# Two-layer transformer block on eight cores: biases spread by a TensorE product, last keys moved straight into group 0's stack, loads issued by GpSimd, score pieces of group 0 first

## The chip, the cores and the metric

The kernel runs on the 8 cores of one Trainium2 chip, all with the same program and with different data. Each core has five engines with queues of their own: PE (TensorE, matrix products), DVE (VectorE), ACT (ScalarE), POOL (GpSimd) and SP (SyncE, which here only issues DMAs). The metric is the device time in microseconds (us) of the slowest core. A core's span runs from its first to its last instruction.

## The reference

Two layers over x of shape (2, 1024, 512), cut to what is computed:

```python
xn = layernorm(x)
# layer 0: 16x16 attention inside each token (dims by dims), and a feed-forward with a routed LoRA
q, k, v = (einsum('bse,edh->bsdh', xn, W) + b for W, b in ((Wq, bq), (Wk, bk), (Wv, bv)))   # q: 32 heads, k, v: 8
attn = softmax(einsum('bsdh,bseh->bsde', q, repeat(k)) / 4); a0 = einsum('bsde,bseh->bsdh', attn, repeat(v))
scores = xn @ gate_w.T + gate_b; r = argmax(scores)           # rank 8, 16, 32 or 64
f0 = xn @ W.T + b + (xn @ A[:r].T) @ B[:, :r].T
x = x + a0 + f0
xn = layernorm(x)
# layer 1: causal attention over 1024 tokens, 32 heads of 16, with rope; and top-2 of 4 LoRA experts
q, k, v = rope(xn @ wq), rope(xn @ wk), xn @ wv
a1 = softmax(causal(q @ k.T / 4)) @ v @ wo
f1 = sum(gate[e] * (xn @ A[e].T @ B[e].T) * 4 for e in top2(xn @ Wr.T))
return x + a1 + f1
```

## The kernel before

A core holds all 1024 tokens of one batch entry in eight tiles of 128 and answers for two of them (tiles 0 and 4, `OWN`). Layer 0 is worked out tile by tile, `step(t)` for t = 0 to 7, and the second layer's projections of tile t - 2 and its rope, transposes and three-way bfloat16 splits (`JOBS`: the keys of eight tiles, the queries of two, 10 jobs; the last are q4, k5, k6, k7) run inside the same steps. Each engine's instructions stand in the order in which the code issues them, and semaphores set the order between engines. Nothing is planned at run time.

The weights come as float32 and are split into a high and a low part. ScalarE writes the high part (`high_of`, L945) and a copy into PSUM (L944), VectorE subtracts (`low_of`, L1344). For the keys' weight ScalarE does this ahead of `step(0)`. In `step(0)` ScalarE begins with the copy of the rank columns' transpose (`mid_t`, L972). TensorE needs that copy for the LoRA product (L671) and before it can transpose the next tile (`turn1`). It waits for the LoRA weights (`lb0_in`) ahead of the feed-forward product of tile 0. VectorE's `step(1)` begins with `sums(0)` (L1138). The biases are broadcast over 128 partitions by one DMA (L323).

Each job's three parts go through DRAM. SP writes them (`write_parts`, L353) in the order of `JOBS`, and loads them back in stacks of 96 rows, group by group (4 heads in a group, 8 groups): `load_queries` (L364) and `load_keys` (L371), three DMAs each. After q4's parts SP loads the second query tile of groups 0 and 1, and it does so after the write of k5, ahead of that of k6. After k7's parts it loads the second half of the keys of groups 0 and 1. GpSimd finishes its arithmetic and fills four rows of ones (`ones_row`, L467).

Layer 1's attention needs, for a group u, twelve score pieces (`S`, L726 on TensorE, 128 queries by 512 keys) whose row maxima VectorE takes (`row_max`, L1385 and L1387), then the shift: `shift` on VectorE, a transpose on TensorE (L732), `shift_copy` on VectorE (L1403), and a DMA from GpSimd that puts two more rows under the stack's queries (`shift_rows`, L529, one DMA a row). Then come the group's eight `X` steps (L754, L760: 98-row products), exponentials on ScalarE (L1072) and the weighted sums (`PV`, L774). `attention_plan` writes this order out: `EARLY` pieces before everything else, `START` events after them, then an event from the rest every so often between the `X` steps, so that all are given by X step 52 of 64:

```python
ahead = [("S", u, n) for qt in range(NQT) for u in range(FIRST) for n in range(qt * HG, (qt + 1) * HG)][:EARLY]
queue = [("S", u, n) for u in range(GROUPS) for n in range(len(PIECES)) if ("S", u, n) not in ahead]
# ... a SHIFT behind the last piece of each group
EARLY, START = FIRST * HG + 2 * HG, 10
```

So 24 pieces run early: the first query tile of groups 0 to 3, and the second of groups 0 and 1. Thirteen of them are issued before, between and right behind the products of the last projections, where the transposes of the keys wait. Score pieces use three PSUM banks in turn (`S_RING`): TensorE may write the next but two only when VectorE has read. VectorE does five row maxima ahead of the rope of k7 and the rest behind it (`EARLY_AT`).

Of the kernel before, what the change touches and what calls it, by code (L numbers as in the profile page):

```python
# [18 lines left out]
ALU = mybir.AluOpType  # L19
# [95 lines left out]
def attention_plan():  # L115
    ahead = [("S", u, n) for qt in range(NQT) for u in range(FIRST) for n in range(qt * HG, (qt + 1) * HG)][:EARLY]
# [36 lines left out]
EARLY, START = FIRST * HG + 2 * HG, 10  # L153
# [14 lines left out]
SECOND_EARLY = 2  # L168

def build(nc, x_d, wq0_d, w0r_d, biases_d, wff_d, lb0_d, wq_d, wk_d, wv_d, wo_d, w1m_d, lb1_d,  # L170
          cos_d, sin_d, mask_d, out_d):
    ctx = ExitStack()
    with ctx:
# [70 lines left out]
        with nc.sbuf_tensor("probs", [P, P_RING, HG, QS], F32) as probs:  # L244
            pass
        wq_p = [sb("wq_hi", [P, CH, EMB], F32R), sb("wq_lo", [P, CH, EMB], F32R)]
# [44 lines left out]
        names = """memz consts bias_in lb0_in wk_in wv_in wq_in wo_in tab_in stair_in  # L291
# [18 lines left out]
        shift_in = [sem(f"shift_in{n}") for n in range(NSTK)]  # L310

# [3 lines left out]


        @block.sync
        def _(sp):
            sp.dma_start(xs[:, 0, :], x_t[0]).then_inc(x_in[0], 16)
            for c in range(CH):  # L320
                sp.dma_start(raws[0][:, c, :], wq0_d[c * P:(c + 1) * P]).then_inc(w0_in[c], 16)
                sp.dma_start(raw0[:, c, NQ:], w0r_d[c * P:(c + 1) * P]).then_inc(w0_in[c], 16)
            sp.dma_start(biases[:, NQ:], biases_d.partition_broadcast(P)).then_inc(S["bias_in"], 16)  # L323
# [32 lines left out]
            def of_group(parts, u):  # L356

                return parts[u % 2, u // 2].rearrange("m (d h) s -> (m d) h s", h=HG)

            def load_queries(u, q0, q1, done):  # L360

                at = 0
                for n in range(NPARTS, 0, -1):
                    sp.dma_start(q_stk[u % NSTK][at:at + n * HD, :, q0:q1],  # L364
                                 of_group(qparts_d, u)[0:n * HD, :, q0:q1]).then_inc(done, 16)
                    at += n * HD

            def load_keys(u, k0, k1, done):
                at = 0
                for n in range(NPARTS, 0, -1):  # L370
                    sp.dma_start(k_stk[u % NSTK][at:at + n * HD, :, k0:k1],  # L371
                                 of_group(kparts_d, u)[(NPARTS - n) * HD:, :, k0:k1]).then_inc(done, 16)
                    at += n * HD

            def load_whole(u):
# [3 lines left out]
                load_queries(u, 0, QS, first_in[u % NSTK])  # L379
                load_keys(u, 0, SEQ, first_in[u % NSTK])  # L380

            def written(*jobs):
# [1146 lines left out]
```

## Time and profile before

| | |
|---|---|
| median of 3 runs | 274.75 us (272.55 to 277.82) |
| the profiled execution, its own time | 272.85 us |
| its span, slowest core (core 7) | 270.9 us |
| spans of the other cores | 265.4 to 270.7 us |
| busy share on core 7: PE, DVE, ACT, POOL | 85%, 74%, 47%, 44% |
| mean granted TensorE clock on core 7 | 0.931 |

The profile is a trace of one execution. A row of the timeline has the start and the duration in us, the engine, the line of the kernel, the operation, output and inputs, the count of merged instructions (xN), and in brackets the engine's idle time before it with what released it. SPq and POOLq are the queues that issue DMAs. DMA rows of the chain are transfers.

### The profile page before, as it was taken

How to read it: one execution, taken by the hardware profiler on the slowest of the kernel's cores; microseconds unless marked ns; L12 is line 12 of the kernel's file. 1: busy time of each engine (PE TensorE's matmuls, PEld its weight loads, DVE VectorE, ACT ScalarE, POOL GpSimd, SP SyncE). 2: the span in 40 equal slices, each digit the busy share in tenths (PEclk: the TensorE clock that was granted, in tenths of full speed). 3: DMA queues.
4: the chain of work that ended last, by engine and by line, in shares of the span. 5: the costliest groups of instructions: out<-in, count | busy, mean ns of one | idle time of the engine just before them, and what ended most of it. 6: DMA issues, size and time to landing. Idle time of an engine off the chain costs nothing.

```text
span 270.9 us, 4762 instructions; the slowest of 8 cores (265.4 to 270.9 us)
## 1 busy us (share of the span) xinstructions
PE 230.7 (85%) x1629; PEld 154.7 (57%) x1629; DVE 200.5 (74%) x492; ACT 128.5 (47%) x239; POOL 120.5 (44%) x119
## 2 busy tenths in 40 slices
PE   0656986999989999999886996449999899999974
PEld 0344764777767878788564751015656566666542
DVE  2666499899999998879899289674788988883101
ACT  3477256843646454531524541005587655766320
POOL 4027374795577889988313800012317512313000
PEclk9987699999999999999999899555999999999997
DMA  7996047400102202022266035624997530000002
GB/s 167 284 299 199 0 134 181 148 8 1 40 20 59 58 2 58 0 66 69 57 122 155 2 87 124 135 66 87 199 224 142 105 50 4 0 3 3 0 2 77
DMA packets 32613, 23.30 MB, mean 86 GB/s; under 512 B 23501, under 2 KB 27085, under 8 KB 32206
## 3 DMA queue, kind: packets, MB, share of 16 engines
q1 hardware_dynamic: 32078, 22.97, 35.5%
q8 instruction: 13, 0.21, 0.4%
q14 instruction: 10, 0.08, 0.1%
q0 software_dynamic: 512, 0.03, 0.1%
HBM read 18.50 MB, written 4.46 MB: 85 GB/s over the span
## 4 chain that ended last, share of the span: by engine, by line
PE 57%; DVE 19%; DMA 10%; issue 5%; ACT 3%; POOL 3%; SPq 2%; DVEq 0%; POOLq 0%; ACTq 0%
PE ps L564 20%; PE ps L774 8%; PE ps L754 7%; PE ps L726 7%; PE ps L570 4%; DMA raws<-in_wk 4%; DVE ps L1150 3%; DMA raw<-in_w0r 2%; PE ps L576 2%; PE ps L671 2%; DVE ps L1168 2%; PE ps L814 2%; DMA k_stk<-kparts 2%; DVE stat L1109 1%; PE ps L760 1%
## 5 line engine op out<-in xcount | busy, mean ns | idle before, releaser
L1072 ACT ACTIVATE probs<-ps 128x1024 f32<-128x1024 f32 (+3 forms) x64 | 43.6, 710 | 49.7 <-PE ps L754 36.3
L1385 DVE CUSTOM_DVE_ANT_0 masked<-ps,stair 128x512 bf16<-128x512 f32 x64 | 41.5, 687 | 12.3 <-PE ps L726 11.9
L726 PE MATMUL ps<-k_stk,q_stk 96*128 96x512 bf16 x96 | 37.5, 423 | 5.8 <-DMA k_stk<-kparts 2.9
L488 POOL TENSOR_TENSOR prod_av<-pe,qkv 128x1024 f32<-128x1024 f32 x15 | 35.7, 2395 | 10.3 <-ACT pe L963 10.3
L477 POOL TENSOR_TENSOR prod_qk<-qkv 128x1024 f32<-128x1024 f32 x16 | 37.9, 2380 | 4.3 <-DVE ps L1168 3.2
L754 PE MATMUL ps<-q_stk,k_stk 98*128 98x256 bf16 (+5 forms) x256 | 31.9, 241 | 2.3 <-DMA q_stk<-shift_t 2.3
L754 PEld LDWEIGHTS ps<-q_stk,k_stk 98*128 98x128 bf16 x256 | 20.6, 100 | 12.9 <-DMA q_stk<-shift_t 3.2
L542 POOL TENSOR_SCALAR_AFFINE_SELECT probs<-probs 128x512 f32<-128x512 f32 x16 | 10.2, 638 | 39.6 <-ACT probs L1072 39.6
L448 POOL TENSOR_TENSOR rstd<-vare,neg_half 128x1 f32<-128x1 f32 x16 | 8.8, 550 | 40.1 <-DVE vare L1114 37.6
L529 POOL DMA_DIRECT2D q_stk<-shift_t x16 | 8.5, 535 | 38.0 <-DVE shift_t L1403 38.0
L774 PE MATMUL ps<-probs,vpad 128*32 128x256 f32 (+5 forms) x512 | 24.4, 311 | 0.0
L1387 DVE TENSOR_REDUCE pmx<-ps 128x1 f32<-128x512 f32 x32 | 20.4, 682 | 4.9 <-PE ps L726 4.9
L938 ACT CAST part<-ps 128x512 bf16<-128x512 f32 x30 | 17.5, 585 | 13.0 <-PE ps L576 6.5
L570 PE MATMUL ps<-ident,xn 128*128 128x128 f32 x64 | 11.3, 306 | 12.5 <-ACT xn L928 9.3
L726 PEld LDWEIGHTS ps<-k_stk,q_stk 96*128 96x128 bf16 x96 | 8.8, 101 | 21.1 <-issue 6.6
L1168 DVE TENSOR_REDUCE ps<-prod_qk 128x128 f32<-128x1024 f32 x16 | 19.4, 1210 | 1.9 <-POOL prod_qk L477 1.9
L1150 DVE TENSOR_REDUCE ps<-prod_av 128x64 f32<-128x1024 f32 x16 | 19.1, 1217 | 0.1
L760 PE MATMUL ps<-identb,stair 128*128 128x88 bf16 x96 | 17.9, 207 | 0.0
L570 PEld LDWEIGHTS ps<-ident,xn 128*128 128x128 f32 x64 | 8.1, 153 | 16.5 <-issue 10.4
L564 PE MATMUL ps<-wff_hi,xn_hi 128*128 128x512 f32 x32 | 14.8, 462 | 2.9 <-DMA lb<-in_lb 2.9
L928 ACT ACTIVATE xn<-xs,nmr,rstd 128x512 f32<-128x512 f32 x16 | 13.1, 816 | 8.8 <-POOL nmr L450 8.8
L774 PEld LDWEIGHTS ps<-probs,vpad 128*32 128x32 f32 x512 | 12.4, 110 | 6.4 <-issue 1.4
(170 smaller groups left out, 526.3 us busy)
## 6 DMA issues: line engine op xcount, KB each, us to landing
kparts<-part SPq DMA_DIRECT2D x16, 192.0 KB, 3.4
xs<-in_x SPq DMA_DIRECT2D x8, 256.0 KB, 5.3
k_stk<-kparts SPq DMA_DIRECT2D x8, 192.0 KB, 3.4
k_stk<-kparts SPq DMA_DIRECT2D x12, 128.0 KB, 4.1
k_stk<-kparts SPq DMA_DIRECT2D x4, 384.0 KB, 5.9
raws<-in_wq SPq DMA_DIRECT2D x4, 256.0 KB, 4.8
raws<-in_wff SPq DMA_DIRECT2D x4, 256.0 KB, 9.3
raws<-in_wk SPq DMA_DIRECT2D x1, 1024.0 KB, 9.5
```

Of the source, the lines that this page charges most:

```text
L477: g.tensor_tensor(prod_qk[:, d:d + h], q[:, d:d + h].unsqueeze(2).broadcast_to([P, h, HD, HKV]), k.unsqueeze(1).broadcast_to([P, h, HD, HK ...
L488: g.tensor_tensor(prod_av[:, d:d + h], pe0[:, d:d + h].unsqueeze(2).broadcast_to([P, h, HKV, HD]), val.unsqueeze(1).broadcast_to([P, h, HK ...
L564: last = te.matmul(bank, xt[a][:, c, :], w[k][:, c, 0:n], start=(i == 0), stop=(stop and i == len(pairs) - 1))
L570: last = te.matmul(bank[:, c * P:(c + 1) * P], src[:, c * P:(c + 1) * P], ident[:, :], start=(c == 0), stop=(c == CH - 1), is_transpose=True)
L726: te.matmul(bank, q_stk[u % NSTK][0:KR, h, qt * P:(qt + 1) * P], k_stk[u % NSTK][0:KR, h, kh * HALF:(kh + 1) * HALF], start=True, stop=Tru ...
L754: last = te.matmul(view[:, b, j * 256 + q0:(j + 1) * 256], k_stk[slot][0:KR + 2, 2 * b + j, kb * P:(kb + 1) * P], q_stk[slot][0:KR + 2, 2 ...
L760: last = te.matmul(view[:, b].rearrange("p (j q) -> p j q", j=2)[:, :, q0:q1], stair[:, k0:k0 + P], identb[:, q0 - at:q1 - at].unsqueeze(1 ...
L774: last = te.matmul(po[j * OW:(j + 1) * OW, q0:QS], vpad[:, kb, (u * HG + j) * VW:(u * HG + j) * VW + OW], probs[:, n % P_RING, j, q0:QS], ...
L1072: sc.activation(probs[:, n % P_RING, :, q0:QS], src, ACT.Exp, scale=SM_SCALE).then_inc(S["x_read"], 1)
L1150: v.tensor_reduce(att_p[:, d:d + h], prod_av[:, d:d + h], AX.X, ALU.add).then_inc(S["att_r"], 1)
L1168: v.tensor_reduce(sc_p[:, d:d + h], prod_qk[:, d:d + h], AX.X, ALU.add).then_inc(S["sc_r"], 1)
L1385: v.tensor_tensor_reduce(masked[:, k % 2, :], src, stair[:, :], 1.0, -3.0e38, ALU.add, ALU.max, col).then_inc(S["s_read"], 1)
```

## The change

Seven things, in the order in which they act.

1. The biases come as one row of one partition, issued right after the first tile of x. Two products with a row of ones spread them over the partitions into PSUM; ScalarE copies 260 of the 772 columns from there, and VectorE sums the others from PSUM.
2. TensorE waits for the LoRA weights at the LoRA product of tile 0.
3. ScalarE splits the keys' weight inside `step(0)`, behind the exponentials of tile 0 and around `rank_columns(1)`; VectorE takes its four low parts at the end of its `step(0)`.
4. The last 128 keys of group 0 (job k7) go by six DMAs, one for each block of 16 rows in the stack, from the tile of the part to the stack, as soon as each part is ready, ahead of the write of k7 to DRAM.
5. GpSimd issues the loads of the second query tiles (groups 0 and 1, then the rows of ones, then the 384 other keys of group 0's second half, then the query tiles of groups 2 and 3).
6. Group 0's shift rows are one DMA from SP; SP then loads the keys of groups 2 and 3, the whole of group 4, and the output weight.
7. `EARLY` is 12: all eight pieces of group 0 that need the first half of the keys, and four of group 1. Group 0's `SHIFT` stands behind one more piece. The plan's remaining queue has 82 events, not 70, in the same 52 X steps.

The diff, cut to its core:

```diff
@@ attention_plan
-    ahead = [("S", u, n) for qt in range(NQT) for u in range(FIRST) for n in range(qt * HG, (qt + 1) * HG)][:EARLY]
+    ahead = ([("S", 0, n) for n in range(SECOND)] + [("S", 1, n) for n in range(HG)])[:EARLY]
...
-        queue.insert(min(at + (2 if u else 0), len(queue)), ("SHIFT", u))
+        queue.insert(min(at + (2 if u else 1), len(queue)), ("SHIFT", u))
...
-EARLY, START = FIRST * HG + 2 * HG, 10
+EARLY, START = SECOND + HG, 10
@@ sync
             sp.dma_start(xs[:, 0, :], x_t[0]).then_inc(x_in[0], 16)
+            sp.dma_start(bias_row, biases_d.unsqueeze(0)).then_inc(S["bias_in"], 16)
...
-            sp.dma_start(biases[:, NQ:], biases_d.partition_broadcast(P)).then_inc(S["bias_in"], 16)
...
+            def last_keys(n, k, blocks):
+
+                sp.wait_ge(S[("hi_r", "mid_r", "low_r")[k]], n + 1)
+                for b in blocks:
+                    sp.dma_start(k_stk[0][b * HD:(b + 1) * HD, :, (T - 1) * P:],
+                                 part[buffer_of(n)][0:GF, 0, place(n, k), :]).then_inc(k7_in, 16)
...
             for n in range(len(JOBS)):
+                if n == len(JOBS) - 1:
+                    last_keys(n, 0, (2, 4, 5))
+                    last_keys(n, 1, (1, 3))
+                    last_keys(n, 2, (0,))
                 write_parts(n)
...
-                elif n == JOBS.index((OWN[1], "q")) + 1:
-                    written(JOBS.index((OWN[1], "q")))
-                    for u in range(SECOND_EARLY):
-                        load_queries(u, P, QS, tile1_in[u])
-            written(*range(len(JOBS) - 3, len(JOBS)))
-            for u in range(SECOND_EARLY):
-                load_keys(u, HALF, SEQ, second_in[u])
-            for u in range(SECOND_EARLY, FIRST):
-                load_queries(u, P, QS, tile1_in[u])
+            written(sp, *range(len(JOBS) - 3, len(JOBS)))
+            load_keys(sp, 1, HALF, SEQ, second_in[1])
             for e in PLAN:
...
+                if e == ("SHIFT", 0):
+                    shift_rows(sp, 0)
+                    for u in range(2, FIRST):
+                        load_keys(sp, u, HALF, SEQ, second_in[u])
+                    for u in range(FIRST, NSTK):
+                        load_whole(u)
+                    sp.wait_ge(S["v_full"], T)
+                    sp.dma_start(wo_raw[:, :, :], wo_d.rearrange(rows, p=P)).then_inc(S["wo_in"], 16)
@@ shift_rows, now for either engine
-                for n in range(2):
-                    g.dma_start(q_stk[slot][KR + n:KR + n + 1, :, :].rearrange("p h s -> p (h s)"),
-                                shift_t[slot][n * HG * NQT:(n + 1) * HG * NQT, :]).then_inc(shift_in[slot], 16)
+            eng.dma_start(q_stk[slot][KR:KR + 2, :, :].rearrange("r h s -> r (h s)"), shift_t[slot][:, :]).then_inc(shift_in[slot] if u else shift0_in, 16)
@@ gpsimd
+            q4, k5, k6 = range(len(JOBS) - 4, len(JOBS) - 1)
+            written(pool, q4)
+            for u in range(2):
+                load_queries(g, u, P, QS, tile1_in[u])
             for n in range(1, NSTK):
                 ones_row(n)
...
+            written(pool, k5, k6)
+            load_keys(g, 0, HALF, SEQ - P, second_in[0])
+            for u in range(2, FIRST):
+                load_queries(g, u, P, QS, tile1_in[u])
@@ tensor
-                    pe.wait_ge(S["lb0_in"], 16)
...
                 pe.wait_ge(S["midt_r"], t + 1)
+                if t == 0:
+                    pe.wait_ge(S["lb0_in"], 16)
                 te.matmul(b_p2, mid_t[:, :], lb0[:, :], start=False, stop=True).then_inc(S["p2_full"], 1)
...
+            te.matmul(b_own, one_row, bias_row[:, n_bias:], start=True, stop=True)
+            te.matmul(b_p2[:, 0:n_bias], one_row, bias_row[:, 0:n_bias], start=True, stop=True).then_inc(S["bias_full"], 1)
...
                     pe.wait_ge(second_in[u], 16 * NPARTS)
+                    if u == 0:
+                        pe.wait_ge(k7_in, 16 * NT)
...
             early_pieces(2)
             sub_job(k7, 1)
-            early_pieces(2)
+            early_pieces(1)
...
-            early_pieces(EARLY - 13)
@@ scalar
                     exponentials0(t)
+                    if t == 0:
+                        act.wait_ge(wff_low, CH)
+                        act.wait_ge(S["wk_in"], 16)
+                        sc.copy(flat(high_ps), flat(raws[0][:, :, :]))
                     rank_columns(t + 1)
+                    if t == 0:
+                        sc.copy(flat(wk_p[0][:, :, :]), flat(raws[0][:, :, :])).then_inc(S["wk_r"], 1)
...
-            act.wait_ge(wff_low, CH)
-            high_of(raws[0], wk_p, "wk_r", "wk_in", 16, high_ps)
@@ vector, step(0)
-                    low_of(t, 0)
                     scores0(t, 1)
...
-                    low_of(t, 1)
                     routing(t + 1)
                     stats(3, 1)
-                    low_of(t, 2)
-                    low_of(t, 3)
+                    for c in range(CH):
+                        low_of(t, c)
```

## Rows read from the trace of the kernel before

**Rows 1.** Stretch: busy PE, PEld, DVE, ACT, POOL (instructions), TensorE clock, DMA share, GB/s
```profile
13.00:25.00 12.00, 7.41 (x21) 4.93 (x20) 7.70 (x18) 9.11 (x16) 6.06 (x6) 0.86 0.99 285
```

**Rows 2.** Timeline, core 7, first 37 us: start, duration, engine, line, [idle before <-releaser]
```profile
18.52 0.79 PE L564 MATMUL ps<-wff_hi,xn_hi 128*128 128x512 f32 x1 [2.88 <-DMA lb<-in_lb]
...
22.78 0.27 PE L651 MATMUL ps<-ident,midm 128*65 128x128 f32 x1
...
23.43 1.89 ACT L945 CAST wk_hi<-raws 128x2048 fp32r<-128x2048 f32 x1
...
25.23 0.25 ACT L972 COPY mid_t<-ps 65x128 f32<-65x128 f32 x1
...
32.91 0.42 DVE L1119 TENSOR_TENSOR qkv<-ps,biases 128x256 f32<-128x256 f32 x1 [3.18 <-PE ps L564]
...
34.27 0.60 ACT L919 ACTIVATE midm<-ps,rmask 128x8 f32<-128x8 f32 x3
...
35.08 1.27 DVE L1344 TENSOR_TENSOR wk_lo<-raws,ps 128x512 fp32r<-128x512 f32 x2
...
36.28 0.41 DVE L1138 TENSOR_REDUCE sm<-pe 128x16 f32<-128x256 f32 x1
```

**Rows 3.** Timeline, core 1, the instruction that answers to the last one above
```profile
33.28 0.41 DVE L1138 TENSOR_REDUCE sm<-pe 128x16 f32<-128x256 f32 x1
```

**Rows 4.** Timeline, core 7, 145 to 164 us: SP, GpSimd and ScalarE around the last keys
```profile
145.53 1.26 SPq L353 DMA_DIRECT2D qparts<-part  x2
...
147.50 7.64 POOL L467 MEMSET k_stk<- 2x2048 f32 x4 [0.29 <-POOL nmr L450]
...
156.23 5.57 SPq L364 DMA_DIRECT2D q_stk<-qparts  x6
...
158.46 0.59 ACT L938 CAST part<-ps 128x512 bf16<-128x512 f32 x1 [1.03 <-PE ps L576]
...
163.01 0.59 ACT L938 CAST part<-ps 128x512 bf16<-128x512 f32 x1 [0.48 <-PE ps L576]
```

**Rows 5.** Chain that ended last: start, duration; the write of the last keys
```profile
164.24 3.49 DMA kparts<-part
```

**Rows 6.** Timeline, core 7, 166 to 183 us: from the last keys to attention
```profile
166.69 4.87 DVE L1387 TENSOR_REDUCE pmx<-ps 128x1 f32<-128x512 f32 x8
...
167.81 3.71 SPq L371 DMA_DIRECT2D k_stk<-kparts  x6
...
173.35 2.01 PE L726 MATMUL ps<-k_stk,q_stk 96*128 96x512 bf16 x4 [2.92 <-DMA k_stk<-kparts]
...
177.50 0.21 DVE L1403 COPY shift_t<-ps 16x128 bf16<-16x128 bf16 x1 [0.37 <-PE ps L732]
...
182.42 1.04 PE L754 MATMUL ps<-q_stk,k_stk 98*128 98x256 bf16 x4 [2.34 <-DMA q_stk<-shift_t]
```

**Rows 7.** Page, costliest groups: GpSimd DMA issues, busy us and mean ns
```profile
L529 POOL DMA_DIRECT2D q_stk<-shift_t x16 | 8.5, 535 | 38.0 <-DVE shift_t L1403 38.0
```

**Rows 8.** DMA view: queue, packets, MB; issues, KB each, us to landing
```profile
q0 software_dynamic: 512, 0.03, 0.1%
...
q_stk<-shift_t POOLq DMA_DIRECT2D x16, 2.0 KB, 2.9
...
biases<-in_biases SPq DMA_DIRECT2D x1, 386.0 KB, 7.9
```

**Rows 9.** Busy by engine between two divisions of attention (one group each)
```profile
207.62:217.27 9.65, 8.93 (x122) 5.40 (x121) 8.50 (x25) 5.54 (x9) 4.92 (x7) 1.00 0.70 128
...
217.27:226.15 8.88, 8.81 (x122) 5.30 (x121) 7.61 (x25) 5.54 (x9) 2.30 (x4) 1.00 0.19 30
```

**Rows 10.** The same view for line 726 alone: score pieces in one group
```profile
217.27:226.15 8.88, 3.67 (x11) 0.89 (x10) 1.00 0.19 30
```

**Rows 11.** Timeline, TensorE: two score pieces, and the next instruction
```profile
227.81 0.60 PE L726 MATMUL ps<-k_stk,q_stk 96*128 96x512 bf16 x2
...
228.25 0.24 PE L754 MATMUL ps<-q_stk,k_stk 98*128 98x86 bf16 x2
```

More of the change, by code:

```diff
@@ L245, in build @@
             pass
+        n_bias = 2 * NQ + NG0
+        with nc.sbuf_tensor("bias_rows", [P, n_bias + EMB + P], F32) as bias_rows:
+            bias_row, one_row = bias_rows[0:1, 0:n_bias + EMB], bias_rows[0:1, n_bias + EMB:]
         wq_p = [sb("wq_hi", [P, CH, EMB], F32R), sb("wq_lo", [P, CH, EMB], F32R)]
@@ L314, in build, with of_group, load_queries, load_keys @@
         block = ctx.enter_context(nc.Block())
+        def of_group(parts, u):
+            return parts[u % 2, u // 2].rearrange("m (d h) s -> (m d) h s", h=HG)
+        def load_queries(eng, u, q0, q1, done):
+            at = 0
+            for n in range(NPARTS, 0, -1):
+                eng.dma_start(q_stk[u % NSTK][at:at + n * HD, :, q0:q1],
+                              of_group(qparts_d, u)[0:n * HD, :, q0:q1]).then_inc(done, 16)
+                at += n * HD
+        def load_keys(eng, u, k0, k1, done):
+            at = 0
+            for n in range(NPARTS, 0, -1):
+                eng.dma_start(k_stk[u % NSTK][at:at + n * HD, :, k0:k1],
+                              of_group(kparts_d, u)[(NPARTS - n) * HD:, :, k0:k1]).then_inc(done, 16)
+                at += n * HD
+        def shift_rows(eng, u):
+            slot = u % NSTK
+            eng.wait_ge(S["s_read"], S_AT[("SHIFT", u)] + 1)
+            eng.dma_start(q_stk[slot][KR:KR + 2, :, :].rearrange("r h s -> r (h s)"), shift_t[slot][:, :]).then_inc(shift_in[slot] if u else shift0_in, 16)
+        def shift_landed(eng, u):
+            if u == 0:
+                eng.wait_ge(shift0_in, 16)
+            else:
+                eng.wait_ge(shift_in[u % NSTK], (u // NSTK + (u % NSTK > 0)) * 16)
+        def written(eng, *jobs):
+            for n in jobs:
+                eng.wait_ge(parts_out[buffer_of(n)], parts_written(n))
         @block.sync
@@ L354, in write_parts @@
                                  part[buffer_of(n)][half * GF:(half + 1) * GF].rearrange("r c m s -> r (c m) s")).then_inc(parts_out[buffer_of(n)], 16)
[L356 to L373, printed above, removed]
             def load_whole(u):
@@ L743, in scores @@
                 if kb == 0:
[L744 removed]
+                    shift_landed(pe, u)
                     if u < NSTK:
@@ L1022, in _ @@
             normal(0, 1)
+            act.wait_ge(S["bias_full"], 1)
+            sc.copy(biases[:, NQ:3 * NQ + NG0], b_p2[:, 0:n_bias]).then_inc(S["bias_r"], 1)
             for c in range(CH):
@@ L1401, in shift_copy @@
                 dve.wait_ge(S["s_full"], k + 1)
-                after(dve, shift_in[u % NSTK], u // NSTK * 32)
+                if u >= NSTK:
+                    shift_landed(dve, u - NSTK)
                 v.tensor_copy(shift_t[u % NSTK][:, :], ps[:, s_bank(k), :].bitcast(BF16)[0:2 * HG * NQT, 0:P]).then_inc(S["s_read"], 1)
```

44 lines of the change are left out of this document (16 added, 28 removed).

## The prediction

> **What bounds the kernel now.** I read the spans of the cores first, then the busy time by stage, then the chain of work that ended last, and last the timeline around each place that the diff touches. The slowest core is core 7. Three stretches matter, and they behave differently.
>
> In the first 36 us nothing is saturated for long. The data arrive at 285 GB/s, TensorE is granted 0.86 of its clock from 13 to 25 us, which means that a part of it runs at the lower level of 1.2 GHz [rows 1]. TensorE first waits 2.88 us for the LoRA weights, then its rank-column transpose ends at 23.05 us, but ScalarE copies that result out only at 25.23 us, because the second half of the keys' weight split (1.89 us, and a copy of the same size before it) stands ahead of it [rows 2]. Step 1 of VectorE (its first instruction is the sum at L1138) begins at 36.28 us on core 7 and at 33.28 us on core 1 [rows 2, 3]; from there VectorE has work without long gaps, so a later or earlier L1138 is passed on.
>
> Around 145 to 182 us the last keys set the pace. Their low part is ready at 163.60 us; the write to DRAM lands at 167.73 us, the load for group 0 is issued from 167.81 us, and TensorE goes on at 173.35 us [rows 4 to 6]. Attention (first product of L754) begins at 182.42 us [rows 6].
>
> From there to the end TensorE is the bound: in the group from 217.27 to 226.15 us it is busy 8.81 of 8.88 us, with VectorE at 7.61 us close behind [rows 9]. A change there is worth what it adds to TensorE, as long as VectorE does not overtake it.
>
> **The start: biases, LoRA wait, keys' weight.** Broadcasting the biases moved 386 KB [rows 8]; at 285 GB/s [rows 1] that is 1.35 us less ahead of the feed-forward weights. The row that replaces it is issued ahead of the first weights and costs one SP issue, about 0.6 us by the pair of 1.26 us [rows 4], on the weights' side. I keep a net gain of 0.45 us for the feed-forward product of tile 0. The two products that spread the biases, and the ScalarE copy, fall before the first weights are split and I cost them at nothing; were that cover gone they would add at most about 2 us, two products of the size of the LoRA ones. The LoRA wait moved to its product is worth little by itself: the feed-forward product still waits for each chunk of its low weights, so its end hardly moves.
>
> The move of the split takes away the copy's delay, 25.23 - 23.05 = 2.2 us. With the 0.45 us the first instruction of routing of tile 1 (L1119) moves from 32.91 to about 30.3 us. But the four low parts of the keys' weight on VectorE, 0.64 us each by the pair of 1.27 us [rows 2], all wait now for the second ScalarE copy, and that one stands behind the rank columns, which end 34.88 - 32.91 = 2.0 us after routing begins [rows 2]. So: 30.3 + 2.0 + 1.9 (the copy) + 2.6 (four low parts) = 36.8 us for L1138, against 36.28 us now. At the lower clock the gain is used up on VectorE and ScalarE, +0.5 us. At the higher clock the transpose, the LoRA product and the projection between take half their time, some 3 us less, and L1138 comes out near 33.9 us, -2.4 us. Which of the two holds? Core 1, whose step 1 begins 3.0 us earlier [rows 3], shows what the last core gains when TensorE isn't left waiting. The change closes two of the gaps, so I take -1.5 us, with the bounds -2.4 and +0.5.
>
> **The last keys.** The six loads of queries that held SP from 156.23 to 161.80 us go to GpSimd. SP can then write the second last keys when their low part is ready, at 159.05 us [rows 4], so after 1.26 us of issue and 3.5 us of landing less one issue they are there near 163.2 us. The last keys come straight from their tile: the last of six loads is issued after 163.60 us behind those of the middle part, about 165.1 us, and lands 2.9 us later [rows 8], near 168.2 us.
>
> GpSimd's new queue, in order: wait for the query parts (written from 145.53 us, there at about 149.7 us), six query loads, four memsets of 7.64 us together [rows 4], three key loads. Its cost of an issue of this shape isn't in the trace. Shown are 16 issues of 2 KB, 0.535 us each on GpSimd's queue [rows 7], together 512 packets or 32 each [rows 8]; the new loads have 64, 128 or 192 rows, 128 in the mean. Below: 0.5 us each, if packets cost nothing. Above: four times that, 2.1 us, if they cost everything. I take 0.9 us, nearer the lower, since on SP an issue of these shapes costs 3.71/6 = 0.6 us [rows 6] against 0.63 us for the writes, whose rows are more. Then: 149.7 + 5.4 + 7.64 = 162.7 us, a wait to 163.2 us, three issues to 165.9 us. On SP three such loads end their issue at 169.7 us and TensorE goes on 3.7 us later [rows 6]; so the second half of group 0 is there at 169.6 us, and the direct path (168.2 us) isn't the last any more. Bounds: 163.2 + 1.5 + 3.7 = 168.4 us and 149.7 + 12.6 + 7.6 + 6.3 + 3.7 = 179.9 us. The first query load also gates a score product inside the keys' projection of the last tile, which ran at about 156 us; at 0.9 us an issue it lands at 149.7 + 2.7 + 3 = 155.4 us and hides; at 2.1 us TensorE would stand there some 3 us.
>
> The Trainium skill, page DMA: Bandwidth & Descriptors, section "Rules for kernel authors", says that spreading transfers over issuing engines brings no bandwidth and saves only issue time. The trace agrees so far as it goes: what SP loses here is issue time, 5.57 us for six loads [rows 4]. The same page ("Latency and other measured facts") puts the first byte of a GpSimd transfer at 1 us against 0.6 us; by that estimate the keys would land 0.4 us later than above.
>
> From the first of these products to attention it takes now 182.42 - 173.35 = 9.07 us, of which 182.42 - 177.71 = 4.71 us lie between the shift's copy and attention [rows 6]. One SP issue (0.63) and a landing of 2.9 us [rows 4, 8] make 3.5 us of it, but one more row maximum (4.87/8 = 0.61 us [rows 6]) stands ahead of the copy: 9.07 - 1.2 + 0.6 = 8.5 us. Attention begins at 169.6 + 8.5 = 178.1 us instead of 182.42: -4.3 us, bounds -5.5 and +6.
>
> **What is given back.** Twelve score pieces less are done ahead of attention (34 before, 22 after, counting the START ones). They were free there, under the wait for the keys. Now 75 instead of 63 lie in attention, in the same 52 steps, 11.5 in a group instead of 9.7. On TensorE a piece costs 0.22 us, 0.44 us for two [rows 11], so 12 x 0.22 = 2.6 us, of which some run at the lower clock, 0.2 us more. On VectorE a group costs 7.61 us with 11 pieces [rows 9, 10]; 0.54 pieces more make 7.94 us, or more if the 1.27 us idle there were all part of a wait; a group of TensorE takes 8.88 + 0.54 x 0.22 = 9.0 us. The two come near each other, with three banks between them; I add 1.0 us for waits, bounds 0 and 6. Sum +3.8 us.
>
> **Sum.** -1.5 - 4.3 + 3.8 = -2.0 us. The profiled execution took 272.85 us, span 270.9 and 1.95 us around it, so 270.85 us; the median shown is 274.75 us, 1.9 us above it, and on that scale I predict 272.7 us.
>
> **Rivals.** All times on the median's scale.
> (a) Faster: TensorE stays at the higher clock early, an issue on GpSimd costs 0.5 us, VectorE stays hidden: -2.4 - 5.5 + 2.6 = -5.3, 269.4 us. For it speaks that core 1 has the early time already; against it that VectorE and GpSimd must both fit.
> (b) Slower: GpSimd's issues are paid by the row. At 2.1 us each the keys arrive at 179.9 us, attention begins 6 us later than now: -1.5 + 6 + 3.8 = +8.3, 283.0 us. The kernel becomes slower than now once attention begins less than 2.3 us earlier, that is keys after 171.6 us, from 0.5 + 0.6 = 1.1 us an issue on; over 2% slower from 1.7 us on. Against it speaks SP's flat cost.
> (c) VectorE becomes attention's bound. One group with the same 11 pieces took 9.65 us [rows 9], 0.77 us more than its neighbour; were that so in all 6.5 groups, +5 in place of +1.0: -2.0 + 4.0 = +2.0, 276.7 us, and up to 279 us with the further half piece a group at 0.61 us.
> (d) The direct keys do nothing, because GpSimd's three loads land last anyway. That is part of the forecast: it gives 1.4 us less than the direct path alone would.
>
> **Chances.** The forecast 0.46, with its own range 270.3 to 275.5 us; (a) 0.25, (b) 0.14, (c) 0.11, the rest 0.04. Two per cent, 5.5 us, is about what a measurement of this kernel can tell from no change. Faster by more (under 269.3 us): half of (a), the lower edge of the forecast and the rest, 0.22. Slower by more (over 280.2 us): (b) and the edge of (c), 0.16. Within: 0.62. The range 267.8 to 279.5 us takes in (a) and (c) and leaves out (b) and the outer edge of (a).
>
> **What would show it.** In the changed profile: L1138 of step 1 between 33.9 and 36.8 us on the last core; the GpSimd issues of queries and keys at 0.5 to 1.0 us each; the first score product on the second half of group 0 near 169.6 us, with GpSimd's load as its releaser and not the direct keys; attention's first product near 178 us; then groups of about 9.1 us with TensorE at 95% or more. Wrong it would be if those issues take over 1.1 us, if TensorE waits on query loads inside the last keys' projection, or if TensorE shows idle before score pieces that VectorE released.

## The result and the profile after

| | before | after |
|---|---|---|
| median of 18 runs each, us | 274.11 | 275.85 |
| lowest to highest, us | 270.79 to 277.82 | 274.11 to 276.94 |
| profiled execution, us | 272.85 | 276.26 |

The ratio of after to before is 1.0079, with a 95% interval of 1.0055 to 1.0104: slower by some 2.2 us, where 2.0 us faster was forecast. In the profiled execution of before, cores 4 to 7 had a lower clock and a longer span than cores 0 to 3, so below the later stretches of before are taken from cores 0 to 3, or from the run with the early part alone, which has the same attention.

The slowest core of after is core 3, with a span of 274.5 us. Its timeline, the rows of four engines put in order of time (columns as in [rows 2]):

```profile
163.02 1.64 POOL L334 DMA_DIRECT2D k_stk<-kparts  x3 [2.94 <-DMA kparts<-part]
...
168.15 2.67 PE L751 MATMUL ps<-k_stk,q_stk 96*128 96x512 bf16 x5 [6.00 <-DMA k_stk<-kparts]
...
173.42 3.74 SPq L334 DMA_DIRECT2D k_stk<-kparts  x6
...
174.80 1.06 PE L779 MATMUL ps<-q_stk,k_stk 98*128 98x256 bf16 x4
...
177.20 1.49 SPq L327 DMA_DIRECT2D q_stk<-qparts  x3
178.74 1.34 SPq L334 DMA_DIRECT2D k_stk<-kparts  x3
180.12 0.42 SPq L435 DMA_DIRECT2D wo_raw<-in_wo  x1
180.79 0.22 PE L757 MATMUL ps<-identb,nshift 128*16 128x128 bf16 x1
181.08 0.21 DVE L1433 COPY shift_t<-ps 16x128 bf16<-16x128 bf16 x1 [0.33 <-PE ps L757]
181.59 0.59 POOL L342 DMA_DIRECT2D q_stk<-shift_t  x1 [3.87 <-DVE shift_t L1433]
...
190.38 1.03 PE L779 MATMUL ps<-q_stk,k_stk 98*128 98x256 bf16 x4 [4.93 <-DMA q_stk<-shift_t]
```

Up to 174.80 us all is at or ahead of the forecast: GpSimd issues a load in 0.55 us, the first piece on group 0's second half (168.15) is released by its keys, and attention begins at 174.80, against 179.26 on the same core of before ([rows 6], at 182.42, is core 7). Then group 1's first X, which is free to go at 185.45, stands until 190.38 for the two shift rows of its group. They were copied out at 181.08 and issued at 181.59, behind the keys of groups 2 and 3, group 4's stack and the output weight, which SP had issued from 173.42 on. The DMA view of the same core for that stretch (KB each, us from issue to landing):

```profile
wo_raw<-in_wo SPq DMA_DIRECT2D x1, 1024.0 KB, 12.6
...
q_stk<-shift_t POOLq DMA_DIRECT2D x1, 4.0 KB, 8.8
```

4 KB take 8.8 us, where the shift rows of before took 2.9 us in the median [rows 8]. That median hides that late rows were there before too. Core 1 of before, group 2's rows in the DMA view, and then, in the timeline, group 2's shift and its first X:

```profile
q_stk<-shift_t POOLq DMA_DIRECT2D x2, 2.0 KB, 7.7
```
```profile
187.83 0.22 PE L732 MATMUL ps<-identb,nshift 128*16 128x128 bf16 x1
...
197.93 0.61 PE L754 MATMUL ps<-q_stk,k_stk 98*128 98x256 bf16 x4 [0.22 <-DMA q_stk<-shift_t]
```

They took 7.7 us beside loads issued by SP, and cost a wait of 0.22 us, because the shift stood 9.9 us ahead of its X. In after group 1's shift (180.79) stands 4.7 us ahead of the time at which its X is free to go, and TensorE waits on every core, 2.6 to 5.4 us (4.3 in the mean), at group 1's first X. The clock falls behind the wait; the windows of core 3 (columns as in [rows 1]):

```profile
186.00:190.00 4.00, 0.00 (x0) 0.00 (x0) 0.33 (x2) 0.00 (x0) 0.00 (x0) 0.93 1.11 315
190.00:194.00 4.00, 3.62 (x29) 2.18 (x30) 1.31 (x4) 1.72 (x2) 0.64 (x1) 0.50 0.79 153
194.00:198.00 4.00, 4.00 (x34) 2.28 (x32) 2.50 (x9) 2.22 (x4) 0.00 (x0) 0.72 0.02 6
```

The granted clock is 0.50 (1.2 GHz, the lower of its two levels) in the four microseconds behind it and 0.72 (both levels) in the next four, where it was 1.00 from 182 to 186 us; that is 4 x 0.50 + 4 x 0.28 = 3.1 us of full speed lost on top of the 4.93 us. So attention's early start is gone by the end of group 0: in the mean of the cores the first division stands at 196.0 us, and at 195.3 us in the run with the early part alone (e4 below). On core 3 the last one follows 266.34 - 174.80 = 91.5 us behind attention's first X (timeline, VectorE):

```profile
198.03 0.21 DVE L1442 RECIPROCAL rsum<-ps 128x8 f32<-128x8 f32 x1 [0.99 <-PE ps L807]
...
266.34 0.21 DVE L1442 RECIPROCAL rsum<-ps 128x8 f32<-128x8 f32 x1 [6.98 <-PE ps L807]
```

### The profile page after: what moved, and what is told of

Read it like the earlier page. It is cut to its first block, busy times and chain, and to the rows that moved or that the text cites. A ratio compares the mean times of both kernels' runs of the same rounds, so it can differ in the third digit from the quotient of the medians.

```text
span 274.5 us, 4768 instructions; the slowest of 8 cores (267.2 to 274.5 us)
## 1 busy us (share of the span) xinstructions
PE 234.6 (85%) x1633; PEld 157.3 (57%) x1633; DVE 201.0 (73%) x492; ACT 128.9 (47%) x240; POOL 124.6 (45%) x126
## 4 chain that ended last, share of the span: by engine, by line
PE 56%; DVE 21%; DMA 9%; issue 6%; SPq 3%; ACT 3%; POOL 1%; DVEq 0%; ACTq 0%; POOLq 0%
PE ps L582 21%; PE ps L751 7%; PE ps L799 7%; PE ps L779 7%; DMA q_stk<-shift_t 3%; PE ps L588 3%; DVE ps L1180 3%; DMA raw<-in_w0r 3%; DVE ps L1198 2%; PE ps L594 2%; PE ps L839 2%; DVE stat L1139 2%; DMA kparts<-part 2%; PE ps L690 2%; DMA k_stk<-kparts 1%
## 5 line engine op out<-in xcount | busy, mean ns | idle before, releaser
L1414 DVE CUSTOM_DVE_ANT_0 masked<-ps,stair 128x512 bf16<-128x512 f32 x64 | 42.1, 688 | 20.7 <-PE ps L751 20.0
L779 PE MATMUL ps<-q_stk,k_stk 98*128 98x256 bf16 (+5 forms) x256 | 33.4, 248 | 4.9 <-DMA q_stk<-shift_t 4.9
L779 PEld LDWEIGHTS ps<-q_stk,k_stk 98*128 98x128 bf16 x256 | 21.5, 104 | 18.2 <-DMA q_stk<-shift_t 5.6
L582 PE MATMUL ps<-wff_hi,xn_hi 128*128 128x512 f32 x32 | 15.4, 482 | 2.4 <-DVE wff_lo L1399 2.1
L1139 DVE BATCH_NORM_STATS2 stat<-xs 128x6 f32<-128x512 f32 x16 | 11.0, 689 | 4.5 <-DMA xs<-in_x 4.2
L582 PE MATMUL ps<-w_lo,xn_hi 128*128 128x452 f32 x32 | 14.1, 441 | 0.0
L582 PE MATMUL ps<-wff_lo,xn_hi 128*128 128x512 f32 x32 | 14.0, 439 | 0.0
```

The lines of the kernel that those rows point to most:

```text
L582: last = te.matmul(bank, xt[a][:, c, :], w[k][:, c, 0:n], start=(i == 0), stop=(stop and i == len(pairs) - 1))
L779: last = te.matmul(view[:, b, j * 256 + q0:(j + 1) * 256], k_stk[slot][0:KR + 2, 2 * b + j, kb * P:(kb + 1) * P], q_stk[slot][0:KR + 2, 2 ...
L1414: v.tensor_tensor_reduce(masked[:, k % 2, :], src, stair[:, :], 1.0, -3.0e38, ALU.add, ALU.max, col).then_inc(S["s_read"], 1)
```

## The experiments

Three theories stood after this. **T1:** the big loads that SP now issues at group 0's shift are ahead of group 1's rows on the DMA engines. **T2:** group 1's shift itself stands too close to the X step that needs it. **T3:** the twelve pieces that moved into the groups, and VectorE's share of them, set the end, and the wait only shows it. The table has for each run its ratio to before, and from the timelines of all eight cores (before: four) the mean start of attention's first X, and the mean time from there to the last division, in us. Each profile is of one execution; that of e9 took 266.44 us, where its median is 268.56.

| run | ratio, 95% interval | first X | first X to last division |
|---|---|---|---|
| before, cores 0 to 3 | 1 | 177.9 | 80.9 |
| after | 1.0079 (1.0055 to 1.0104) | 173.9 | 89.6 |
| e1, loads behind group 1's copy | 1.0046 (1.0015 to 1.0077) | 173.6 | 88.8 |
| e2, wo alone behind it | 1.0059 (1.0025 to 1.0093) | 174.2 | 88.9 |
| e3, e1 with 24 pieces | 0.9747 (0.9707 to 0.9787) | 174.8 | 80.4 |
| e4, early part alone | 0.9938 (0.9904 to 0.9971) | 179.4 | 81.0 |
| e5, rows ahead of loads | 0.9991 (0.9954 to 1.0027) | 171.9 | 85.4 |
| e6, 24 pieces alone | 0.9799 (0.9743 to 0.9855) | 174.6 | 80.2 |
| e7, e6 without direct keys | 0.9928 (0.9890 to 0.9965) | 178.7 | 80.6 |
| e8, e6 with SP's loads | 0.9965 (0.9929 to 1.0000) | 179.2 | 80.4 |
| e9, e5 with wo first | 0.9857 (0.9819 to 0.9895) | 172.1 | 82.1 |
| e10, e9 with GpSimd's rows | 1.0006 (0.9978 to 1.0033) | 173.5 | 86.1 |
| e11, e6 with START 7 | 0.9909 (0.9878 to 0.9940) | 174.3 | 84.5 |
| e12, e9 with 16 pieces | 0.9859 (0.9811 to 0.9907) | 176.3 | 82.0 |

### e1 and e2: the loads held back

```diff
                 if e == ("SHIFT", 0):
                     shift_rows(sp, 0)
                     for u in range(2, FIRST):
                         load_keys(sp, u, HALF, SEQ, second_in[u])
+                elif e == ("SHIFT", 1):
+                    sp.wait_ge(S["s_read"], S_AT[e] + 1)
                     for u in range(FIRST, NSTK):
                         load_whole(u)
                     sp.wait_ge(S["v_full"], T)
                     sp.dma_start(wo_raw[:, :, :], wo_d.rearrange(rows, p=P)).then_inc(S["wo_in"], 16)
```

e2 has the two new lines behind `load_whole(u)`, so that only wo is held. (Group 4's stack is six transfers; the twelve of the expectation take in the keys of groups 2 and 3.)

> The changed kernel with one thing put back: SyncE issues group 4's stack and the 1 MB of wo only once group 1's shift copy has been read, as before the change (keys of groups 2 and 3 still go out at group 0's shift). T1, the loads ahead of the shift rows: group 1's 4 KB of shift rows land within about 3 us of their issue (8.8 us in the changed kernel's profile), the 2.6 to 5.4 us that each core waits at group 1's first X go to under 0.5 us, the TensorE clock of 0.50 just after that wait is gone, and the time falls by 5 to 7 us, to 269 to 271 us, below the kernel before. T2, the shift itself stands too late in the plan: the copy is at the same place, so with a landing of 3 us a wait of 0 to 1 us stays and little is won after it; the time falls by 1 to 2 us. T3, the twelve score pieces that are no longer done ahead set the end: group 1's X start earlier but wait for pieces later, and the time stays within 1 us of the changed kernel's 275.9 us.

> As the run before, but only the 1 MB of wo is held back behind group 1's shift copy; group 4's stack still goes out at group 0's shift. T1 with wo as the cause: the shift rows land in 3 to 4 us and the time is that of the run before within 0.5 us. T1 with the amount of bytes ahead as the cause, whatever they are: group 4's stack is 12 of the 13 transfers ahead, its bytes are about as many as wo's, so half of the wait stays (1 to 3 us) and the time lies between the two. T2 and T3: no difference to the changed kernel above 1 us.

Neither came near T1's 269 to 271 us: 274.33 and 274.06 us. In e2 group 1 still waits, with group 4's stack alone in front (core 1):

```profile
190.63 1.04 PE L781 MATMUL ps<-q_stk,k_stk 98*128 98x256 bf16 x4 [3.92 <-DMA q_stk<-shift_t]
```

In e1 group 1's rows land in time, and the wait has moved on by one group. Its core 0, the DMA view around the rows of groups 1 and 2, and then the timeline:

```profile
q_stk<-shift_t POOLq DMA_DIRECT2D x1, 4.0 KB, 3.3
...
q_stk<-shift_t POOLq DMA_DIRECT2D x1, 4.0 KB, 10.1
```
```profile
191.10 0.59 POOL L342 DMA_DIRECT2D q_stk<-shift_t  x1 [3.57 <-DVE shift_t L1435]
...
201.20 1.04 PE L781 MATMUL ps<-q_stk,k_stk 98*128 98x256 bf16 x4 [4.76 <-DMA q_stk<-shift_t]
```

The first division comes 6.7 us earlier than in after (189.3 against 196.0 in the mean), the second only 0.5 us (205.5 against 206.0). Holding the loads only chooses the group that waits. By the times alone this looked like T3; the rows show a moved wait.

### e3 and e6: the old order of the pieces

```diff
-    ahead = ([("S", 0, n) for n in range(SECOND)] + [("S", 1, n) for n in range(HG)])[:EARLY]
+    ahead = [("S", u, n) for qt in range(NQT) for u in range(FIRST) for n in range(qt * HG, (qt + 1) * HG)][:EARLY]
...
-        queue.insert(min(at + (2 if u else 1), len(queue)), ("SHIFT", u))
+        queue.insert(min(at + (2 if u else 0), len(queue)), ("SHIFT", u))
...
-EARLY, START = SECOND + HG, 10
+EARLY, START = FIRST * HG + 2 * HG, 10
```

e6 is after with this alone (and the early pieces issued at the places of before); e3 has the held loads of e1 too.

> The first run's kernel (both loads held back) with the order of the score pieces of before: 24 pieces ahead over four groups instead of 12 over two, group 0's shift at its old place. T3, the twelve pieces and VectorE's share set the end: attention starts later by the 4 to 7 us that the new order had won, but the pieces inside the groups are fewer, first to last division takes 64 us instead of 68, and the time is equal to or below that of the first run. T1: the start that is won counts, so this kernel is slower than the first run by 1 to 4 us and close to the kernel before (within 1 us).

> The changed kernel with only the order of the score pieces undone (24 pieces ahead over four groups); group 4's stack and wo still go out at group 0's shift. With both the old order and the loads held the time was 0.975 of the kernel before. If the order alone is what cost the gain, because it leaves group 1's shift only 6 us ahead of the time where its rows are needed and makes 12 pieces dearer, this is 0.975 too (266 to 267 us), and the rows may land 8 us after their issue without a wait. If the early loads cost by themselves, it stands between: 268 to 271 us.

266.14 and 266.46 us, 2.5% and 2.0% faster than before. The order of the pieces alone turns the change from a loss into a gain, with the loads where the change puts them; the intervals of e3 and e6 overlap, so holding them as well is not shown to add anything. e3 came out 8 us below e1, so T1's expectation had the sign wrong; T3's had it right, but for a reason that e9 takes away below. And attention starts no later for its twelve more pieces ahead than 0.7 us in the mean (174.6 against 173.9): they lie under TensorE's wait for the keys, 6.00 us of it in after at 168.15. Core 0 of e6:

```profile
175.37 0.28 PE L757 MATMUL ps<-identb,nshift 128*16 128x128 bf16 x1
...
184.46 0.61 PE L779 MATMUL ps<-q_stk,k_stk 98*128 98x256 bf16 x4
```

Group 1's shift comes 1.4 us behind attention's first X (173.95) and 9.1 us ahead of group 1's first; in after 6.0 us behind and 4.7 us ahead (180.79 to 185.45). Its rows take 2.7 to 7.4 us to land on the cores of e6, and no X waits for them.

### e4: the early part alone

The kernel before with parts 1 to 3 of the change.

> The kernel before with the early part of the change alone: biases spread by a product, the LoRA wait at its product, the keys' weight split after the first router scores. The prediction gave it -1.5 us (bounds -2.4 to +0.5). The profiles of before and after put the first sum at 36.83 and 35.88 us on their latest cores: -0.9 us, if what follows keeps it. If the loads of the keys' weight and the stages behind it set the end instead, 0; if the bias rows ahead of the first weights cost more than they give, up to +0.5.

0.9938, that is -1.7 us (interval -2.6 to -0.8), which has the forecast -1.5 us inside. The profiles do not show the way: VectorE's sum at the start of step 1 (L1138 of before) begins at 33.3 to 35.2 us on cores 0 to 3 of before and at 34.3 to 35.4 us on the eight cores of e4, and attention's first X is no earlier in the table. Single executions of before lie up to 7 us apart, so one profile of each cannot show 1.7 us.

### e5, e9, e10, e12: the change's order, with the waits taken out

e5 puts every group's rows on SP's queue ahead of the big loads, e9 also wo ahead of group 4's stack:

```diff
-                    for u in range(FIRST, NSTK):
-                        load_whole(u)
-                    sp.wait_ge(S["v_full"], T)
-                    sp.dma_start(wo_raw[:, :, :], wo_d.rearrange(rows, p=P)).then_inc(S["wo_in"], 16)
-                elif e[0] == "X" and e[2] == T - 1 and e[1] + NSTK < GROUPS:
-                    load_whole(e[1] + NSTK)
+                elif e[0] == "SHIFT":
+                    shift_rows(sp, e[1])
+                    if e[1] == 1:
+                        sp.wait_ge(S["v_full"], T)
+                        sp.dma_start(wo_raw[:, :, :], wo_d.rearrange(rows, p=P)).then_inc(S["wo_in"], 16)
+                        for u in range(FIRST, NSTK):
+                            load_whole(u)
+                    elif e[1] + NSTK - 2 < GROUPS:
+                        load_whole(e[1] + NSTK - 2)
...
-                if e[0] == "SHIFT" and e[1]:
-                    shift_rows(g, e[1])
```

With it the stacks of groups 5 to 7 go out at a shift too, and no longer behind a group's last X. e10 has `shift_landed(sp, e[1])` in place of `shift_rows(sp, e[1])`, and keeps GpSimd's two lines; e12 is e9 with all eight first pieces of groups 0 and 1 ahead (`EARLY` 16).

> The changed kernel with its 12 pieces ahead, but every group's shift rows go out on SyncE's queue ahead of the big loads: group 1's rows before group 4's stack and wo, group 2's before group 5's stack, and so on. In the run with the loads held behind group 1's copy the wait had only moved: on core 0 group 2's rows were issued at 191.10 and landed 10.1 us later, and TensorE waited 4.76 us at group 2's first X (201.20). T1, bytes ahead of the rows: both waits go, the first division stays where that run had it (186.6 to 191.0 us by core) and the stretch from first to last division takes the 67 us of the changed kernel's undisturbed groups instead of 72 to 75; the time falls to 268 to 270 us. T3, VectorE's pieces set the end: what is no longer waited for is waited for at a piece, the stretch stays at 71 us or more, and the time is 272 to 275 us.

> The run with every group's rows ahead of the big loads, with wo issued in front of group 4's stack instead of behind it. In that run no group's first X waited for its rows any more, but ScalarE waited 3.2 to 4.3 us for wo at the fifth block of group 1 and TensorE 2.3 to 3.4 us for ScalarE's exponentials behind it (194.40 us on core 2), so one wait had taken the other's place. T1, the 12 pieces cost in the groups about what the prediction gave them (+3.8 us) and the rest is waits for transfers: with wo about 5 us earlier the wait goes, the first two divisions stand 10.5 to 11.5 us apart instead of 11.0 to 15.2, the stretch from first to last division takes 67 to 68 us, and the time falls by 2 to 3 us, to 0.985 to 0.992 of the kernel before; what is left to the 0.980 of the 24 pieces is the pieces' price less what the shorter start wins. T3, VectorE sets the end: no gain, 0.999.

> As the run before, but GpSimd issues the shift rows again and SyncE issues a big load only once the rows of that group have landed. If the bytes ahead of the rows made them late, they land 2 to 3.5 us after GpSimd's issue with nothing in front, no first X waits, and the time is that of the run before within 1 us (the loads start some 3 us later, so a wait for wo of up to 1 us may come). If GpSimd's queue itself is what is late while SyncE's queue is in use, its rows take 5 us or more here too for group 2 (group 5's stack and wo are moving then), and group 1's first X waits again.

> The run with the rows and then wo ahead of the other loads (0.986), with 16 pieces ahead instead of 12: eight of group 0 and eight of group 1. The profiles give from attention's first X to the last division 82.1 us (mean of the cores) with 12 pieces ahead and no wait, and 80.2 us with 24: 0.16 us for a piece that moves into the groups. If that is what a piece costs, four pieces less in the groups win 0.6 us there; if TensorE still waits for the keys in front of attention (173.6 us at the latest), they cost nothing ahead, so 0.983 to 0.984. If they lengthen the line in front of the first X instead (0.54 us each), up to 1.5 us slower: 0.991. If the order with 24 is better for another reason (group 0's shift without the piece in front of it, group 1's shift further ahead), 0.978 to 0.980.

In e5 no first X waits, but 271.51 us is above T1's 268 to 270: ScalarE now waits for wo, and TensorE behind it. The waits of core 2, 184 to 206 us (us in total, times, longest):

```profile
ACT wo_hi L1118 <- DMA wo_raw<-in_wo: 4.3, 1, 4.3
...
PE ps L780 <- ACT probs L1103: 3.4, 1, 3.4
```

e9 takes this out too, and reaches 268.56 us with the change's own twelve pieces. Its core 3 in the windows in which after stood still:

```profile
186.00:190.00 4.00, 4.00 (x61) 2.42 (x62) 3.46 (x11) 3.12 (x7) 0.64 (x1) 1.00 0.44 97
190.00:194.00 4.00, 4.00 (x53) 2.83 (x56) 3.80 (x12) 3.73 (x7) 1.96 (x3) 1.00 0.80 152
194.00:198.00 4.00, 2.81 (x32) 1.39 (x28) 3.91 (x13) 1.24 (x3) 1.72 (x2) 1.00 0.27 55
```

TensorE works, at a clock of 1.00. Attention up to the last division takes 82.1 us instead of after's 89.6. Of the 7.5 us between them 6.7 lie ahead of the second division (25.4 against 32.1 us from the first X), where after waits for rows; the other 0.7 us are not traced. What is left to e6's 80.2 us is 1.9 us for twelve pieces in the groups. The other runs bear this price out: from the second division to the last the six kernels with twelve pieces ahead take 56.7 to 57.5 us in the mean of their cores, the seven with 24 ahead 55.1 to 55.4. One group of each in the windows (core 0 of e9, then of e6; the second line of each is the score pieces alone):

```profile
218.31:227.29 8.98, 8.88 (x123) 5.69 (x122) 8.12 (x28) 5.60 (x9) 1.27 (x2) 1.00 0.01 2
...
218.31:227.29 8.98, 3.73 (x12) 0.96 (x12) 1.00 0.01 2
```
```profile
217.26:225.61 8.35, 8.35 (x121) 5.40 (x119) 7.29 (x22) 5.51 (x9) 1.26 (x2) 1.00 0.01 2
...
217.26:225.61 8.35, 3.31 (x10) 0.79 (x9) 1.00 0.01 2
```

TensorE is busy 8.88 of 8.98 us with two pieces more, and VectorE idles 0.86 us. So the pieces have a price, but a small one, and the wait is not its shadow: T3 falls.

e10 tells when GpSimd's rows are late. With nothing big in flight those of group 1 land in 2.7 us on core 0 (2.3 to 3.0 on all cores); those of group 2, issued while wo and group 4's stack move, in 6.1 us (4.6 to 6.1), and group 2's first X waits (core 0, DMA view, then timeline):

```profile
q_stk<-shift_t POOLq DMA_DIRECT2D x1, 4.0 KB, 2.7
...
q_stk<-shift_t POOLq DMA_DIRECT2D x1, 4.0 KB, 6.1
```
```profile
198.00 1.04 PE L782 MATMUL ps<-q_stk,k_stk 98*128 98x256 bf16 x4 [2.71 <-DMA q_stk<-shift_t]
```

So its time (272.34 us) was not that of e9, as the first case expected; of the second case, a queue that is late by itself, the late rows of group 2 came and the wait at group 1 did not. GpSimd's rows are late where big loads are in flight, and not where none are; whether rows on SP's own queue would be as late beside the same loads, e10 does not tell.

e12 won nothing over e9 (0.9859 against 0.9857), for a reason of its own. With 16 pieces ahead, the one piece that stands in front of group 0's shift (part 7 of the change) needs the second half of group 1's keys. Core 0 of e12, that piece and then the shift's transpose:

```profile
172.12 0.61 PE L752 MATMUL ps<-k_stk,q_stk 96*128 96x512 bf16 x1 [5.04 <-DMA k_stk<-kparts]
172.66 0.28 PE L758 MATMUL ps<-identb,nshift 128*16 128x128 bf16 x1
```

TensorE waits there 3.2 to 5.9 us on every core, and the first X comes 4.2 us later in the mean than in e9, some 2 us of which may be that e9's profiled execution was 2.1 us under its median. From the second division to the last e12 takes 55.2 us, 1.4 us less than e9. That the later start takes back what the four pieces win is the reading that fits the equal times; no run shows it by itself.

### e7 and e8: which part of the loads brings the start forward

e7 reads group 0's last keys back from DRAM by GpSimd; e8 gives GpSimd's loads back to SP, with the direct keys kept. Both are e6 otherwise.

```diff
@@ e7, sync
-                if n == len(JOBS) - 1:
-                    last_keys(n, 0, (2, 4, 5))
-                    last_keys(n, 1, (1, 3))
-                    last_keys(n, 2, (0,))
@@ e7, gpsimd
+            written(pool, len(JOBS) - 1)
+            load_keys(g, 0, SEQ - P, SEQ, k7_in)
...
@@ e8, sync
+                elif n == JOBS.index((OWN[1], "q")) + 1:
+                    written(sp, JOBS.index((OWN[1], "q")))
+                    for u in range(2):
+                        load_queries(sp, u, P, QS, tile1_in[u])
...
+            load_keys(sp, 0, HALF, SEQ - P, second_in[0])
+            for u in range(2, FIRST):
+                load_queries(sp, u, P, QS, tile1_in[u])
...
@@ e8, gpsimd
-            for u in range(2):
-                load_queries(g, u, P, QS, tile1_in[u])
...
-            load_keys(g, 0, HALF, SEQ - P, second_in[0])
-            for u in range(2, FIRST):
-                load_queries(g, u, P, QS, tile1_in[u])
```

> The run with the 24 pieces, with the last keys of group 0 read back from DRAM by GpSimd after they are written, instead of straight from SBUF. The prediction put the direct path at 168.2 us, hidden behind GpSimd's keys at 169.6. The DRAM path has to write (about 3.4 us) and read back (about 3 us) after the last part is done: if the direct path matters, the first piece on group 0's second half comes 3 to 5 us later and the time rises by 2 to 4 us; but 24 pieces ahead give TensorE work until about then, so if they cover it, under 1 us.

> The run with the 24 pieces, with the loads that GpSimd issues put back on SyncE's queue (direct keys kept). The prediction gave attention's start -4.3 us for the whole of this part, and took GpSimd's issue at 0.9 us a load, where the profile of after shows 0.55 to 0.59. If taking twelve or so issues off SyncE's queue is what brought the start forward, the time rises by 2 to 4 us against the run with the 24 pieces; if the direct keys did it, by under 1 us.

Against e6, e7 loses 0.0129 x 272.3 = 3.5 us and e8 4.5 us; attention starts 4.1 and 4.6 us later. Each alone takes nearly all of the 4.8 us that e6 has over e4, because TensorE waits for the later of the two paths (core 4 of e7, then of e8):

```profile
174.42 1.99 PE L749 MATMUL ps<-k_stk,q_stk 96*128 96x512 bf16 x4 [4.76 <-DMA k_stk<-kparts]
```
```profile
171.88 2.01 PE L751 MATMUL ps<-k_stk,q_stk 96*128 96x512 bf16 x4 [3.35 <-DMA k_stk<-kparts]
...
177.65 2.69 PE L751 MATMUL ps<-k_stk,q_stk 96*128 96x512 bf16 x5 [1.66 <-DMA k_stk<-kparts]
```

In e8 the second wait is for group 1's keys, which SP issues behind the loads it has taken back.

### e11: a shorter start

`EARLY, START = FIRST * HG + 2 * HG, 7` in e6.

> The run with 24 pieces ahead, with 7 instead of 10 entries between them and attention's first X: three pieces of group 1 and 2 less at TensorE's 0.54 us each there. If the shift rows of group 0 have landed by then (they take about 3 us from their issue and five pieces take 2.7 us), the first X cannot come much earlier, the pieces are only pushed into the groups, and the time is the same within 1 us or up to 1 us worse; if TensorE's line of pieces sets the start, 1 to 1.5 us faster, 0.975.

269.68 us, 1.1% above e6, more than either case expected. Attention does not start earlier (its first X now waits for its own rows), and three fewer START pieces put group 1's shift later: the wait of after is back. Core 0:

```profile
176.54 1.03 PE L779 MATMUL ps<-q_stk,k_stk 98*128 98x256 bf16 x4 [1.23 <-DMA q_stk<-shift_t]
191.37 1.04 PE L779 MATMUL ps<-q_stk,k_stk 98*128 98x256 bf16 x4 [3.60 <-DMA q_stk<-shift_t]
```

T1 and T2 are thus two halves of one cause: landings of 6 us and more while big loads move, and a shift that stands less far ahead of its X than that. Group 1's shift stands 4.7 us ahead in after and 9.1 us in e6; in e11 it is 6.5 to 8.1 us, and the rows take 7.3 to 9.6. e9 takes away the first half, e6 the second (and on some cores, with rows that land in 2.7 to 3.2 us, the first as well), and either ends the wait.

## Why the prediction was wrong

**The early part** was right in its number: -1.5 us forecast, -1.7 us measured (e4). The mechanism is not shown. In after the sum at L1168 starts at 35.88 us on its latest core, inside 33.9 to 36.8, but cores 0 to 3 of before lie there or earlier. The text read the 3.0 us between cores 1 and 7 as TensorE left waiting; in that profile cores 0 to 3 begin at 33.3 to 35.2 us, cores 4 to 7 at 36.2 to 36.8, and the granted clock was 0.932 to 0.955 on the former and 0.920 to 0.931 on the latter.

**The last keys and the start** were right in the mechanism and too small. GpSimd's issue costs 0.55 to 0.59 us, not 0.9, near the lower bound. The first piece on the second half came at 168.15 us, 169.6 forecast, with GpSimd's load as releaser. From that piece to the first X it took 174.80 - 168.15 = 6.65 us instead of 8.5: the shift's rows were costed at 3.5 us behind the copy, and on core 3 the first X comes 2.2 us behind it, with no wait for them. Against e4 attention starts 179.4 - 173.9 = 5.5 us earlier in the mean, and against cores 0 to 3 of before 4.0 us with the early part in it; 4.3 was forecast. Rival (b) is gone. (By its own sum its limits of 1.1 and 1.7 us an issue are 1.2 and 1.8.) Of (d), that the direct keys do nothing, the opposite holds: e7 loses 3.5 us without them.

**What is given back** is the step that failed: "Sum +3.8 us". Its pieces are even dearer in the text than on the chip: 2.8 us and 1.0 us of waits on VectorE forecast, 1.1 to 1.9 us measured (e9 against e4 and e6). (The 34 and 22 pieces ahead count group 0's shift among them; the 63 and 75 left, which the sum uses, are right.) But this was the whole of the term, and attention up to the last division took 89.6 - 81.0 = 8.6 us longer than in e4. Of this, 6.2 us (6.7 against e9) lie ahead of the second division: the wait for group 1's shift rows, 4.3 us in the mean, and the lower clock behind it. Two edits made it, and the prediction counted both at nothing without naming their cover: the plan's new order leaves four more pieces of group 1 to be done before its shift, which so comes 6 us after attention's first X (1.4 us on core 3 of before), and SP issues group 4's stack and wo ahead of group 1's rows instead of behind them. On what would be late next once the keys come early, the text looked at the end of group 0's shift and not at group 1's.

With the measured terms the sum is -1.7 - 5.5 + 8.6 = +1.4 us, and the time moved by +2.2 us (1.5 to 2.9 by the interval); the 0.8 us between them is not traced, with one profile of each. Rival (c), 276.7 us, gave nearly this time, by another mechanism: VectorE does not bind in e9, and in after TensorE's idle time ahead of the X step is released by a DMA, which the prediction's list of signs did not hold.

## What to carry over

Work done ahead is free only while its cover lasts, and it also buys the lead of everything planned behind it: before taking pieces out of a covered wait, read for each later group how long its last preparation stands ahead of its first use. A small transfer that an engine will wait for goes ahead of the big loads, or with more lead than they take to move; holding the loads back by an event moved the collision to the next group (e1, e10). The change with the 24 pieces left ahead (e6) beats both kernels, before by 2.0% and after by 1 - 0.9799/1.0079 = 2.8%.

## What was not expected of the hardware

A transfer of 4 KB on GpSimd's queue lands in 2.7 us with nothing big in flight and, in the cases shown, in 6.1 to 10.1 us beside SP's loads, though it has a queue of its own. The Trainium skill, page DMA: Bandwidth & Descriptors, section "Queues, rings and completion order", says that each DMA engine takes turns between the queues, a packet at a time, and also that the write which reports a landing comes only after every earlier write of that DMA engine, across its queues. By the first alone 4 KB would pass between SP's packets, and the 8.8 us of after do not agree; with the second the report would wait for SP's loads, and the 8.8 us would agree. Whether the data or the report of their landing is what waits, no run here shows, nor how long rows on SP's own queue take, since the trace has no landing for them. And a wait of 4.93 us was followed by a clock of 0.50 for 4 us, so that it cost more than half as much again.
